# Loading x by whole rows, centring behind six chunks, and filler products on TensorE in a transformer layer on eight cores

## What was changed

- `y_tok` is laid out by whole rows of a chunk (`NJ, D`) and no longer in four blocks of 512 columns, so that a chunk's load writes 2048 elements in a row on each partition.
- wqk is asked for once the first chunk of x is there; the centring of wqk (a mean on TensorE, a subtraction on VectorE) moves from slot 1 to slot 5, and the key columns of the first eight chunks are made two per slot in slots 6 to 9.
- wo comes in 16 pieces between those of wv, and no piece before both halves of attention are done (`s_ay` 32); wv pieces 2 and 3 wait for the same; x for the residual waits for the sixth value product.
- Of the norms, 0 moves into the wait for the transposed row maximum, and 1 behind it.
- `fill(n, b)` makes n products of `idt` and `kf` into bank b that nothing reads, in eleven places behind the last chunk.

```diff
-        y_tok = carve(R0, BF16, 4, NJ, 512)
+        y_tok = carve(R0, BF16, NJ, D)
...
-                e.dma_start(out=y_tok[:, :, jc, :],
-                            in_=xT[jc, :, :].rearrange("p (b t) -> p b t", b=4, t=512)).then_inc(s_x[jc], 16)
+                e.dma_start(out=y_tok[:, jc, :], in_=xT[jc, :, :]).then_inc(s_x[jc], 16)
...
+            def load_wo(c):
+                e.dma_start(out=wo_sb[:, c, :],
+                            in_=woH[c // 4, :, (c % 4) * D:(c % 4 + 1) * D]).then_inc(s_wo[c // 4], 16)
             e.wait_ge(s_ST, 32)
             load_wv(0)
             load_wv(1)
-            e.wait_ge(s_ay, 20)
-            load_wo(0)
-            load_wo(1)
-            e.wait_ge(s_ay, 24)
-            load_wo(2)
-            load_wo(3)
-            e.wait_ge(s_ay, 28)
+            e.wait_ge(s_ay, 32)
             load_wv(2)
             load_wv(3)
             for i in range(4, 16):
-                if i == 6:
-                    e.wait_ge(s_ay, 32)
+                load_wo(i - 4)
                 e.wait_ge(s_v, i - 3)
                 load_wv(i)
+            for c in range(12, 16):
+                load_wo(c)
...
         def sp_program(e):
-            e.dma_start(out=wqk_f..., in_=wqkH[:, :]).then_inc(s_wqk, 16)
             (idt and h64p)
+            e.wait_ge(s_x[0], 16)
+            e.dma_start(out=wqk_f..., in_=wqkH[:, :]).then_inc(s_wqk, 16)
...
-            e.wait_ge(s_ay, 32)
+            e.wait_ge(s_v, 6)
             for ic in range(3):
                 load_xb(ic)
...
(act_program)
-                if slot % 2 == 1 and slot >= 3:
+                if 7 <= slot < 11:
+                    k_scale(2 * slot - 14)
+                    k_scale(2 * slot - 13)
+                if slot % 2 == 1 and slot >= 11:
                     k_scale(slot - 3)
                     k_scale(slot - 2)
-                if slot % 4 == 3 and slot >= 7:
+                if slot == 8:
+                    kf_evict(0)
+                if slot % 4 == 3 and slot >= 11:
                     kf_evict((slot - 7) // 4)
...
(dve_program: max_row, then the slots)
                 e.reduce_max(m_bf[...], mx[...], axis=AX).then_inc(s_mb, 1)
+                if hf == 0:
+                    norm(0)
                 e.wait_ge(s_tr, hf + 1)
...
-                if slot == 1:
+                if slot == 5:
                     center()
...
-            norm(0)
             row_max0(NJ - 6)
             row_max0(NJ - 5)
-            norm(1)
             row_max_pair(0)
             row_max_pair(1)
             max_row(0, 4)
-            for jc in range(2, NJ):
+            for jc in range(1, NJ):
                 norm(jc)
...
(pe_program)
+            def fill(n, b):
+                for _ in range(n):
+                    e.matmul(bank[b], idt[0:64, :], kf[0:64, 0:512], start=True, stop=True)
             for slot in range(NJ):
-                if slot == 1:
+                if slot == 5:
                     center_mean()
-                if slot >= 2:
+                if slot == 8:
+                    k_transpose(0)
+                if 6 <= slot < 10:
+                    k_tok(2 * slot - 12)
+                    k_tok(2 * slot - 11)
+                if slot >= 10:
                     k_tok(slot - 2)
-                if slot % 4 == 2 and slot >= 6:
+                if slot % 4 == 2 and slot >= 10:
                     k_transpose((slot - 6) // 4)
                 if slot >= 8:
                     score0(*divmod(slot - 8, 4))
                 transposes(slot)
             k_tok(NJ - 2)
             k_transpose_pair(0)
+            fill(6, 0)
             score0(NG - 2, 0)
-            score0(NG - 2, 1)
+            fill(2, 0)
             k_tok(NJ - 1)
-            score0(NG - 2, 2)
-            score0(NG - 2, 3)
+            for ic in range(1, 4):
+                fill(3, 0)
+                score0(NG - 2, ic)
             score0_pair(0)
+            fill(4, 2)
             k_transpose_pair(1)
+            fill(3, 2)
             score0_pair(1)
+            e.wait_ge(s_rm, 27)
+            fill(12, 6)
             max_transpose(0, 4)
+            fill(5, 6)
             for hf in range(2):
...
                 scores_t(hf, 1)
+                if hf == 0:
+                    fill(4, 6)
...
(output products)
                             if c % 4 == 0:
-                                e.wait_ge(s_wo[c // 4], 16)
+                                e.wait_ge(s_wo[c // 4], 64)
```

More of the change, by code:

```diff
@@ L106, in build_program @@
                  carve(R0 + 96 * KB, BF16, 16, 128), carve(R0 + 100 * KB, BF16, 16, 128)]
-        wv_early = [carve(R0 + 88 * KB, BF16, 16, 128), carve(R0 + 92 * KB, BF16, 16, 128)]
         sg = [carve(R3 + KB * i, BF16, 512) for i in range(6)]
@@ L183, in wv_buf @@
         def wv_buf(i):
-            return wv_early[i - 2] if i in (2, 3) else wv_sb[i % 4]
+            return wv_sb[i % 4]
         def burst_base(i):
@@ L202, in load_wv @@
                             in_=wvH[i, :, :]).then_inc(s_wv[i % 4], 16)
-            def load_wo(q):
-                e.dma_start(out=wo_sb[:, 4 * q:4 * q + 4, :].rearrange("p c o -> p (c o)"),
-                            in_=woH[q, :, :]).then_inc(s_wo[q], 16)
+            def load_wo(c):
+                e.dma_start(out=wo_sb[:, c, :],
+                            in_=woH[c // 4, :, (c % 4) * D:(c % 4 + 1) * D]).then_inc(s_wo[c // 4], 16)
             e.wait_ge(s_ST, 32)
@@ L250, in sp_program @@
         def sp_program(e):
-            e.dma_start(out=wqk_f.rearrange("p c q -> p (c q)"), in_=wqkH[:, :]).then_inc(s_wqk, 16)
             e.dma_start(out=idt[:, :], in_=idt_in[:, :]).then_inc(s_idt, 16)
             e.dma_start(out=h64p[:, :], in_=h64p_in[:, :]).then_inc(s_idt, 16)
+            e.wait_ge(s_x[0], 16)
+            e.dma_start(out=wqk_f.rearrange("p c q -> p (c q)"), in_=wqkH[:, :]).then_inc(s_wqk, 16)
             def load_xb(ic):
@@ L467, in stats @@
                 for b in range(4):
-                    e.bn_stats(bn[jc % 2][:, b, :], y_tok[:, b, jc, :]).then_inc(s_bn, 1)
+                    e.bn_stats(bn[jc % 2][:, b, :], y_tok[:, jc, 512 * b:512 * b + 512]).then_inc(s_bn, 1)
                 e.wait_ge(s_bn, 4 * jc + 4)
@@ L474, in norm @@
                 e.wait_ge(s_T, 2 * jc + 2)
-                yv = y_tok[:, :, jc, :]
+                yv = y_tok[:, jc, :]
                 e.tensor_scalar(yv, yv, mv[:, jc, 0:1], rstd[:, jc:jc + 1],
@@ L623, in y_cols @@
             def y_cols(jc, dc):
-                return y_tok[:, dc // 4, jc, (dc % 4) * 128:(dc % 4 + 1) * 128]
+                return y_tok[:, jc, dc * 128:(dc + 1) * 128]
             def transposes(jc):
```

## What the kernel has to compute

```python
x = x + attn(layernorm(x), Wq, Wk, Wv, Wo)
x = x + ffn(layernorm(x), W1, W2, W3)

def attn(h, ...):                  # h: 2 x 4096 x 2048
    qf, kf = h @ Wq.T, h @ Wk.T    # rank 64
    scores = einsum('hr,bir,bjr->bhij', ones(16, 64), qf, kf)   # the same for all 16 heads
    a = softmax(scores)
    v = (h @ Wv.T) split into 16 heads
    return (a @ v, heads joined) @ Wo.T

def ffn(x, W1, W2, W3):            # hidden size 8192
    return fwht(silu(x @ W1.T) * (x @ W3.T)) @ W2.T
```

## The kernel as it stood

| | before |
|---|---|
| median of 3 runs | 1974.13 us (1974.1 to 1974.72) |
| the profiled execution | 1974.8 us, span 1973.2 us on its slowest core |
| TensorE products busy | 1916.3 us (97%) |
| VectorE busy | 497.6 us (25%) |
| ScalarE busy | 299.5 us (15%) |
| TensorE's waits for x (L633) | 41.2 us in total |
| chain that ended last | PE 93%, DVE 4%, DMA 2%, issue 1% |
| issue to landing, median: x (32 of 512 KB) | 51.6 us |
| wv (16 of 512 KB) / wo (4 of 2048 KB) | 5.5 us / 24.9 us |

### Its profile

How to read it: one execution, slowest core, us unless ns; L and a number is a source line. 1 busy time by engine, 2 the same in 40 slices (tenths; PEclk the granted TensorE clock), 3 DMA queues, 4 the chain that set the end, 5 groups by cost and what they waited for, 6 DMA issues and landing times.

```text
span 1973.2 us, 24996 instructions; the slowest of 8 cores (1970.7 to 1973.2 us)
## 1 busy us (share of the span) xinstructions
PE 1916.3 (97%) x10012; PEld 886.0 (45%) x10012; DVE 497.6 (25%) x716; ACT 299.5 (15%) x493; POOL 135.9 (7%) x248
## 2 busy tenths in 40 slices
PE   5679999999999999999999999999999999999999
PEld 5534444444444444444444444444444334444445
DVE  7994605000552111111111111111113330000000
ACT  5752031011001111111111111111112220000000
POOL 4000000000000000000000000000001010010100
PEclk9989999999999999999999999999999999999999
DMA  9930009542965999999999999999989566491940
GB/s 156 158 53 1 1 1 168 118 77 43 218 187 91 96 79 98 102 94 79 100 102 94 76 102 102 91 79 103 102 61 139 76 117 140 95 161 43 152 97 30
DMA packets 87152, 191.49 MB, mean 97 GB/s; under 512 B 24320, under 2 KB 41984, under 8 KB 84352
## 3 DMA queue, kind: packets, MB, share of 16 engines
q0 software_dynamic: 47424, 134.23, 46.7%
q1 hardware_dynamic: 34368, 46.87, 27.9%
q10 hardware_dynamic: 5248, 8.78, 1.7%
HBM read 286.33 MB, written 16.78 MB: 154 GB/s over the span
## 4 chain that ended last, share of the span: by engine, by line
PE 93%; DVE 4%; DMA 2%; issue 1%; POOL 0%; ACT 0%; DVEq 0%; another core or an unknown queue 0%; ACTq 0%; POOLq 0%
PE pp L871 23%; PE pp L857 22%; PE pp L882 20%; PE pp L769 8%; PE pp L798 6%; PE pp L813 6%; PE pp L759 3%; DVE bn L468 3%; PE pp L931 3%; DMA arena<-xT 2%; PE pp L839 1%; PE pp L826 1%; PE pp L690 1%; DVE mx L481 1%; PE pp L667 0%
## 5 line engine op out<-in xcount | busy, mean ns | idle before, releaser
L871 PE MATMUL pp<-arena 128*128 128x512 bf16 x2048 | 463.4, 379 | 0.0
L857 PE MATMUL pp<-arena 128*128 128x512 bf16 x2048 | 462.9, 379 | 0.0
L882 PE MATMUL pp<-arena 128*128 128x512 bf16 x1792 | 392.3, 379 | 0.2 <-DVE arena L595 0.2
L857 PEld LDWEIGHTS pp<-arena 128*128 128x128 bf16 x2048 | 200.3, 98 | 241.7
L871 PEld LDWEIGHTS pp<-arena 128*128 128x128 bf16 x2048 | 197.7, 98 | 247.3 <-issue 13.2
L882 PEld LDWEIGHTS pp<-arena 128*128 128x128 bf16 x1792 | 172.7, 98 | 217.3 <-issue 13.6
L595 DVE TENSOR_TENSOR arena<-arena,pp 128x512 bf16<-128x512 bf16 x128 | 88.1, 688 | 601.3 <-PE pp L871 601.3
L401 ACT ACTIVATE arena<-pp 128x512 bf16<-128x512 f32 x128 | 76.4, 597 | 785.9 <-PE pp L857 785.9
L769 PE MATMUL pp<-arena 128*128 128x512 bf16 x768 | 167.8, 379 | 0.0
L769 PEld LDWEIGHTS pp<-arena 128*128 128x128 bf16 x768 | 74.5, 98 | 91.7 <-issue 3.4
L798 PE MATMUL pp<-arena 128*128 128x512 bf16 x512 | 110.7, 379 | 0.0
(11 more groups left out here) (85 smaller groups left out, 974.5 us busy)
## 6 DMA issues: line engine op xcount, KB each, us to landing
arena<-w1H POOLq DMA_DIRECT2D x64, 512.0 KB, 9.3
arena<-w3H POOLq DMA_DIRECT2D x64, 512.0 KB, 8.4
arena<-w2H POOLq DMA_DIRECT2D x64, 512.0 KB, 7.0
arena<-xT POOLq DMA_DIRECT2D x32, 512.0 KB, 51.6
arena<-arena SPq DMA_DIRECT2D x120, 128.0 KB, 13.1
arena<-wvH POOLq DMA_DIRECT2D x16, 512.0 KB, 5.5
arena<-woH POOLq DMA_DIRECT2D x4, 2048.0 KB, 24.9
arena<-xT SPq DMA_DIRECT2D x8, 1024.0 KB, 6.6
```

The lines of the kernel that those rows point to most:

```text
L857: mm = e.matmul(bank[u % 2], w1_sb[a % 4][:, c, :], y2[:, c, tt * 512:(tt + 1) * 512], start=(c == 0), stop=(c == 15))
L871: mm = e.matmul(bank[2 + u % 2], w3_sb[a % 4][:, c, :], y2[:, c, tt * 512:(tt + 1) * 512], start=(c == 0), stop=(c == 15))
L882: mm = e.matmul(bank[4 * (p % 2) + tc], hp[:, b, (4 * tg + tc) * 128:(4 * tg + tc + 1) * 128], w2_sb[q % 16][:, b % 4, :], start=(b == 0), ...
```

## A guess before measuring

TensorE waits for other engines until about 131 us, then is busy to the end, so time saved at the start counts in full. Sum 4 + 1 + 3.5 - 1, given as 7.5 to 9 us faster: 1966 us, range 1959 to 1972.

## Measured

New time over old: 1.0132, so slower.

The changed kernel takes 2000.4 us (median of 4, 1999.96 to 2001.24), 26 us more than before; the ratio to the kernel before is 1.0132, 95% interval 1.0119 to 1.0145. The cores now end at two levels, in the profiled execution six at 1982 to 1984 us and two at 1999 us. Over the four executions 17 of 32 core spans lie at 1995 to 2000 us, the others at 1981 to 1985 us.

The account below looks back on a forecast made before the run.

Parts of the forecast that it names:

- 4 us for an earlier last chunk: While x arrives: chunk 31 about 4 us earlier, from faster loads, a first chunk not behind wqk, and centring moved.
- 3.5 us for the fillers: Behind the last chunk: about 4 us from a clock kept at 2.4 GHz, less 0.5 us where a filler outlasts its wait.
- With VectorE's pace unchanged from chunk 8 on, I expect chunk 31 about 4 us earlier.: While x arrives: VectorE's pace from chunk 8 stays as it was, so chunk 31, at 117.2 us before, comes 4 us earlier.
- The first chunk comes earlier without wqk ahead of it, and VectorE is ahead when the centring comes.: At the start: the first chunk no longer waits behind 1 MB of wqk; centring moves to when VectorE is ahead.
- Longer rows load a little faster.: Loads of x: a chunk of 0.52 MB takes 3.1 to 3.2 us, where 158 GB/s gives 3.32 us.
- The norms leave the chain, 1 us.: Behind the last chunk: one norm of 0.64 us leaves the chain, the other moves into a wait; about 1 us gained.
- With the fillers the clock should stay at 2.4 GHz: about 4 us, less 0.5 us.: First two groups and score products between: no half clock, about 4 us gained, less 0.5 us where a filler outlasts its wait.
- wo, wv and x just fit into the value products.: Value products, 110.7 us: 8.4 MB wo, 7.3 MB wv and 3.1 MB x should just fit; 1 us loss allowed.

## Review

### Why the prediction was wrong

I forecast 1966 us, faster by 7.5 to 9 us; it became 2000.4 us. Two terms of the sum, 4 us for an earlier last chunk and 3.5 us for the fillers, had the wrong sign, and each is worth about half of the 26 us. **The main causes are a lockstep of TensorE and ScalarE while the key columns of eight chunks are caught up (12.2 us), and fillers that run at 1.2 GHz on some of the cores (12.4 us).** What is left of the later centring and the catching up adds 4.5 us, and the whole rows with the moved norms give 3 us: 12.2 + 12.4 + 4.5 - 3 is the 26 us measured. These are the steps of one order of taking the change apart, so they add up by construction; with the fillers taken out last their share could be another.

- **"With VectorE's pace unchanged from chunk 8 on, I expect chunk 31 about 4 us earlier."** This step failed. I followed x and VectorE and did not follow the way from the centred weights to the first score. With the centring in slot 5 (the turn of the sixth chunk), key columns for eight chunks are made two chunks a slot. The key columns of a pair wait for ScalarE's scaling of the pair before; that scaling stands behind ScalarE's copies of a chunk; and TensorE makes the transposes that are copied only behind the key columns of the pair before. A turn takes 7.3 to 7.9 us instead of 3.28, VectorE waits 14.1 us for three scores, and the last statistics start at 129.8 to 132.4 us, not 117.1 to 118.9. With the fillers out, the kernel took 1988.0 us; with the transposes also put ahead of the key columns in those four slots alone, 1975.8 us. Part of a turn is the clock that fell with it: the key columns of a pair took 2.93 and 3.14 us, against 1.95 us once the transposes stood first. The Trainium skill (TensorE: Matmul & The Clock Gate, section "Architectural detail: the array is 16× 32×32, not 1× 128×128") says that ScalarE and VectorE work strictly in order. The trace agrees: on core 3 the key columns of a pair were done at 43.25 us, and ScalarE, idle until 44.19 us, scaled them only at 46.55 us, behind the copies of a chunk.
- **The first chunk comes earlier without wqk ahead of it, and VectorE is ahead when the centring comes.** The first half is right: the first statistics start at 8.9 us instead of 12.7 (slowest cores). The lead did not last: with the fillers out and the lockstep opened, the last statistics still start 1.7 us later than before (119.5 against 117.8 us in the mean of the cores), and the kernel took 1975.8 us, against 1971.3 us with the centring in slot 1. In that run VectorE waited 1.4 us for the mean, subtracted for 2.29 us and waited 2.4 us for scores; how the 4.5 us divide among these was not measured.
- **Longer rows load a little faster.** Right: 170 GB/s where it was 158, 3.08 us a chunk (0.524 MB over 170 GB/s). With the old centring and no fillers the last statistics start 2.1 us earlier in the mean of the cores (115.7 against 117.8). There VectorE waits for x only at the first two chunks (8.6 us), and its own slot of 3.28 us sets the end; as wqk is asked for first in that run, it does not test the 4 us.
- **The norms leave the chain, 1 us.** Mis-sized, 0.3 us: from the last statistics to the first product with the exponentials took 12.3 us before and 12.0 us in the run with the old centring and no fillers.
- **"With the fillers the clock should stay at 2.4 GHz: about 4 us, less 0.5 us."** This failed twice. On six cores of the profiled execution the clock stayed up, but the net gain was 1.0 us and not 3.5: the products with the exponentials gained 1.7 us over the run without fillers (33.7 against 35.4 us up to the last 1536 columns), and the fillers outlasted their waits by 0.7 us (12.7 against 12.0 us from the last statistics to the first of those products). On cores 2 and 3 the clock fell to 1.2 GHz at about 130 us, ahead of the first filler (131.3 and 130.9 us), and stayed there through all 45 fillers and the work between them; it was up again at about 161 us, behind the first products with the exponentials, which begin at about 158 us and are over 128 rows. There the stretch from the last statistics to those products took 26.1 and 25.5 us. As the time is that of the slowest core, and by the spans of the cores two to six of eight were slow in each of the four executions, the kernel paid it in all four. Without fillers it took 1988.0 us, with as many fillers over 128 rows 1988.1 us; there, on a core whose clock was down when the fillers began at 130.87 us, it was back at 2.4 GHz from 134 us.
- **wo, wv and x just fit into the value products.** Right: on core 3 the transfers ran nearly to the end of that stage (203 GB/s from 450 to 500 us, 43 GB/s from 510 to its end at 515.7 us), faster than the 159 GB/s assumed, and TensorE waited for none of them.

The Trainium skill (the same page, section "What's actually happening") says that the gate goes by how busy TensorE has lately been, and its table gives a busy engine 2.4 GHz. The trace does not agree for these products, if busy is what the profile counts as busy: on core 3 TensorE was busy without a gap from 130 to 158 us and the granted clock was 0.50. The measurement decides.

What stays open is why the clock falls just there in the changed kernel. With the same fillers added to the kernel before, on all eight cores the clock was at 2.4 GHz when they began and stayed, and the time was 1975.5 against 1976.5 us. In the changed kernel TensorE waits for VectorE's row maxima up to the last chunk, and the clock goes up and down between 100 and 130 us on most cores, but which cores pay changes from one execution to the next. From 126 to 130 us TensorE was busy for 1.6 us on the two cores that pay, for 1.8 us on a third that does not, and for 3.0 us on the other five. The lockstep, which made VectorE late, is the likeliest part of the change to have led to this, but fillers with the lockstep opened were not run, and no run told what makes the difference.

### What to carry to other kernels

When work is put off and caught up later, follow one turn of the catching up through each engine's order: if engine A's late work waits for B, and B's reply stands behind something that A makes only after that work, the turn's length is the sum of both and no longer the larger of them. A filler belongs in a gap only if it is shorter than the gap at the lower clock too; ahead of the chain's next link it is work on the chain. What a better clock gives back is to be set against that: here it was 1.7 to 2.2 us against 0.7 to 1.4 us, next to nothing, and a loss of 13 us wherever the clock was down under fillers over 64 rows.

### What the runs showed of the hardware

- Fillers over 64 rows and 512 columns, with score products over 64 and 65 rows and a few short products and transposes between them, kept TensorE busy from 130.9 to 157.8 us (core 3), and the granted clock stayed at 0.50; with as many fillers over 128 rows, begun at 130.87 us on a core whose clock was down, it was at 0.76 from 132 to 134 us and at 1.00 from there. A clock that was up when the 64-row fillers began stayed up on six cores of the changed kernel and on all eight of the kernel before with fillers.
- The cast load of x (f32 to bf16, eight cores at once) moved 170 GB/s with 4 KB on each partition in a row and 158 GB/s with four runs of 1 KB, both from 50 to 100 us.
